# Loads reordered ahead of and behind a skewed distance matrix in DRAM

### Which function is being tuned?

```python
x = x + vmap(align_one)(ctx, layernorm(x))      # per batch b:
#   D = pairwise euclidean distances (77 x 512) of the context and the normalized x
#   R = dynamic time warping cost over D; walk back from the end along the argmin
#   row j of the result = sum of the context rows i with (i, j) on the path
x = x + ffn(layernorm(x))
#   ffn: quantize input to uint8 and weights to int8 per row, linear, relu,
#        quantize again (one scale for the whole tensor), linear
```

### What does the change do?

The whole skewed matrix in DRAM was zeroed before, by nine DMAs; now one DMA zeroes the last 16 rows of 33 of every chunk, and GpSimd clears as much less of the SBUF tile that it reads. The loads of x for batches 4 to 7 stand directly behind it, then both halves of w1 and the biases; before, w1's halves, the last x and the biases stood between other loads and the first two stores of distances. Three of the four loads of path constants move from there to behind the last read of distances. VectorE takes the first maxima of w1 two batches later.

```diff
             load_x(3)
-            sp.dma_start(RAW[:, 0:8, :], w1_v[:, 0:8, :]).then_inc(weights_in[0], 16)
-            load_x(4)
-
             sp.wait_ge(cost_zeroed, 1)
-            for b in range(B):
-                sp.dma_start(cost_dram[b, 0:C * SK * CW].rearrange("(c t) -> c t", c=C),
-                             COST[C * b:C * b + C, :]).then_inc(cost_dram_zeroed, 16)
-            sp.dma_start(cost_dram[:, C * SK * CW:].rearrange("b (o n) -> (b o) n", o=1),
-                         COST[0:B, 0:C * CW]).then_inc(cost_dram_zeroed, 16)
-            load_x(5)
-            load_x(6)
-            sp.dma_start(columns[0:T, :], columns_in[0:T, 0:S]).then_inc(columns_ready, 16)
-            sp.dma_start(bases[0:T, :, :], columns_in[0:T, S:S + 2 * P].rearrange("p (n c) -> p n c", n=2)).then_inc(columns_ready, 16)
-            sp.dma_start(ctx_rows[T:T + 3, :, :], rows_in[:, 0:B * D].rearrange("o (b d) -> o b d", b=B)).then_inc(columns_ready, 16)
+            sp.dma_start(cost_dram.rearrange("b (c z) -> (b c) z", c=C)[:, T * CW:], COST[:, 0:C * CW]).then_inc(cost_dram_zeroed, 16)
+            for b in range(4, B):
+                load_x(b)
+            for h in range(2):
+                sp.dma_start(RAW[:, 8 * h:8 * h + 8, :], w1_v[:, 8 * h:8 * h + 8, :]).then_inc(weights_in[h], 16)
+            with nc.allow_non_contiguous_dma(reason="2048 words, off the critical path"):
+                sp.dma_start(bcol[:, 0:NF], b1.rearrange("(n p) -> p n", p=P)).then_inc(biases_in, 16)
+                sp.dma_start(bcol[:, NF:NF + K], b2.rearrange("(n p) -> p n", p=P)).then_inc(biases_in, 16)
             sp.wait_ge(cmean_zeroed, 1)
             sp.dma_start(cmean_store[T:T + 3, 0:B * B // 2], rows_in[:, B * D:B * D + B * B // 2]).then_inc(columns_ready, 16)
-            sp.wait_ge(cost_dram_zeroed, 16 * (B + 1))
+            sp.wait_ge(cost_dram_zeroed, 16)
...
-                if b == 0:
-                    load_x(7)
-                    with nc.allow_non_contiguous_dma(reason="2048 words, off the critical path"):
-                        sp.dma_start(bcol[:, 0:NF], b1.rearrange("(n p) -> p n", p=P)).then_inc(biases_in, 16)
-                        sp.dma_start(bcol[:, NF:NF + K], b2.rearrange("(n p) -> p n", p=P)).then_inc(biases_in, 16)
-                if b == 1:
-                    sp.dma_start(RAW[:, 8:16, :], w1_v[:, 8:16, :]).then_inc(weights_in[1], 16)
                 if b >= 1:
                     read_costs(b - 1)
             read_costs(B - 1)
+            sp.dma_start(columns[0:T, :], columns_in[0:T, 0:S]).then_inc(columns_ready, 16)
+            sp.dma_start(bases[0:T, :, :], columns_in[0:T, S:S + 2 * P].rearrange("p (n c) -> p n c", n=2)).then_inc(columns_ready, 16)
+            sp.dma_start(ctx_rows[T:T + 3, :, :], rows_in[:, 0:B * D].rearrange("o (b d) -> o b d", b=B)).then_inc(columns_ready, 16)
...
-            g.memset(COST, 0.0).then_inc(cost_zeroed, 1)
+            g.memset(COST[:, 0:C * CW], 0.0).then_inc(cost_zeroed, 1)
...
-                for n in {3: [0], 4: [1], 5: [2], 6: [3], 8: [4], 9: range(5, 12)}.get(b, []):
+                for n in {5: [0], 6: [1], 7: [2], 8: [3, 4], 9: range(5, 12)}.get(b, []):
                     w1_max(n)
```

### Where does the old version spend its time?

How to read it: one execution, slowest core, us unless ns; L and a number is a source line. 1 busy time by engine, 2 the same in 40 slices (tenths; PEclk the granted TensorE clock), 3 DMA queues, 4 the chain that set the end, 5 groups by cost and what they waited for, 6 DMA issues and landing times.

```text
span 518.1 us, 6418 instructions
## 1 busy us (share of the span) xinstructions
PE 398.8 (77%) x1877; PEld 188.9 (36%) x1898; DVE 394.3 (76%) x1289; ACT 328.8 (63%) x474; POOL 157.3 (30%) x132
## 2 busy tenths in 40 slices
PE   2989784893312344689989999999989999999592
PEld 2655351221101121343334444444434444444230
DVE  5899966499999998668759986766776976865154
ACT  2556448569930344457658888888979957754360
POOL 2035343000000000040059100000000799999377
PEclk9999977555555555569989999999999999999887
DMA  8997955100063000027716767100020879898814
GB/s 275 336 337 139 202 65 66 33 1 2 1 259 116 0 2 0 1 82 297 291 82 274 295 271 296 81 0 1 1 81 1 361 266 376 300 373 306 331 58 162
DMA packets 34075, 83.17 MB, mean 161 GB/s; under 512 B 15523, under 2 KB 15856, under 8 KB 27053
## 3 DMA queue, kind: packets, MB, share of 16 engines
q1 hardware_dynamic: 33520, 82.86, 46.3%
q10 hardware_dynamic: 528, 0.00, 0.0%
HBM read 45.77 MB, written 36.46 MB: 159 GB/s over the span
## 4 chain that ended last, share of the span: by engine, by line
PE 35%; issue 13%; DMA 13%; DVE 13%; ACT 11%; SPq 8%; POOL 6%; ACTq 0%; POOLq 0%; DVEq 0%
PE bank L1283 22%; DMA cost_dram<-big 5%; POOL w1q_store L492 4%; DVE big L917 4%; PE bank L1170 4%; PE bank L1217 4%; SPq L329 3%; DMA xq_store<-in_L_ffn_w 3%; ACT xq_store L577 2%; POOL w1q_store L487 2%; ACT big L683 2%; DMA b_dram<-aff 2%; DVE part L891 2%; DMA big<-h_dram 1%; PE bank L1264 1%
## 5 line engine op out<-in xcount | busy, mean ns | idle before, releaser
L1283 PE MATMUL bank<-xq_store,w1q_store 128*128 (+1 forms) x502 | 113.1, 383 | 1.5 <-DVE xq_store L1026 0.9
L665 ACT ACTIVATE big<-bank,aff 128x512 f32<-128x512 f32 x128 | 99.6, 778 | 20.3 <-PE bank L1283 8.4
L1334 PE MATMUL bank<-w2q_store,xq_store 128*128 128x512 bf16 x440 | 98.9, 384 | 7.6 <-DVE xq_store L1074 7.0
L487 POOL TENSOR_TENSOR w1q_store<-w1q_store,ctx_rows 128x512 f32<-128x512 f32 x32 | 50.9, 1624 | 130.1 <-DMA ctx_rows<-b_dram 118.1
L1074 DVE TENSOR_SCALAR xq_store<-big 128x2048 bf16<-128x2048 f32 (+1 forms) x35 | 55.7, 1613 | 28.6 <-ACT big L683 28.3
L1043 DVE TENSOR_REDUCE hmax<-big 128x1 f32<-128x2048 f32 x30 | 68.0, 2281 | 11.8 <-ACT big L665 11.7
L683 ACT ACTIVATE big<-big,magic,qsc 128x2048 f32<-128x2048 f32 (+1 forms) x35 | 65.1, 1935 | 17.9 <-DMA big<-h_dram 15.4
L1283 PEld LDWEIGHTS bank<-xq_store,w1q_store 128*128 128x128 bf16 x512 | 49.9, 99 | 59.2 <-issue 3.4
L1334 PEld LDWEIGHTS bank<-w2q_store,xq_store 128*128 128x128 bf16 x448 | 43.7, 98 | 62.6 <-DVE xq_store L1074 10.0
L470 POOL TENSOR_SCALAR big<-big,limits 77x512 f32<-77x512 f32 x7 | 6.5, 934 | 145.0 <-DVE limits L946 135.0
L1195 PE MATMUL bank<-walked,walk 128*128 128x1 bf16 x91 | 17.0, 186 | 42.4 <-DVE big L917 42.4
(11 more groups left out here) (174 smaller groups left out, 641.7 us busy)
## 6 DMA issues: line engine op xcount, KB each, us to landing
h_dram<-big SPq DMA_DIRECT2D x16, 1024.0 KB, 3.8
big<-h_dram SPq DMA_DIRECT2D x16, 1024.0 KB, 7.7
x_dram<-big SPq DMA_DIRECT2D x8, 1024.0 KB, 3.9
w1q_store<-x_dram SPq DMA_DIRECT2D x8, 1024.0 KB, 5.2
big<-in_x SPq DMA_DIRECT2D x7, 1024.0 KB, 12.9
out<-w1q_store SPq DMA_DIRECT2D x7, 1024.0 KB, 5.0
xq_store<-in_L_ffn_w SPq DMA_DIRECT2D x2, 2048.0 KB, 16.7
xq_store<-in_L_ffn_w SPq DMA_DIRECT2D x1, 4096.0 KB, 14.1
```

The lines of the kernel that those rows point to most:

```text
L487: g.tensor_tensor(XB[:, odd, q, :], XB[:, odd, q, :], b2row, ALU.add).then_inc(x2_biased, 1)
L665: a.activation(H[n % 4][:, f, :], bank[f % 6][:, :], ACT.Relu, bias=aff[:, 1, f:f + 1], scale=aff[:, 0, f:f + 1]).then_inc(hidden_ready, 1)
L1283: last = t.matmul(bank[f % 6][:, :], W1[:, k, f * P:f * P + P], tokens(k), start=(k == 0), stop=(k == K - 1))
L1334: last = t.matmul(bank[4 * odd + q][:, :], HQ[:, odd, f, q * P:q * P + P], W2[:, f, :], start=(f == 0), stop=(f == NF - 1))
```

### How long did it take before?

| | |
|---|---|
| time, median of 3 | 520.67 us (518.74 to 543.64) |
| the profiled execution's own time | 519.94 us |
| its span in the profile | 518.1 us |
| PE busy | 398.8 us (77%) |
| DVE (VectorE) busy | 394.3 us (76%) |
| ACT (ScalarE) busy | 328.8 us (63%) |
| POOL (GpSimd) busy | 157.3 us (30%) |
| DMA | 83.17 MB, mean 161 GB/s |

### What happened to the run time?

Slower: a run takes 1.5% more time than it did.

The changed kernel takes 528.84 us (median) against 520.53 us before, measured side by side: a ratio of 1.0149, 95% interval 1.0119 to 1.0179, that is 7.8 us more (6.2 to 9.3). The profiled execution spans 528.3 us. Executions that ran under a lower TensorE clock occur with most versions and are left out of all ratios, so a median beside a ratio may lie off it; the trace of the third experiment is of such an execution, and is read only up to 166 us, where its granted clock is no lower than the changed kernel's.

The account below looks back on a forecast made before the run. The prediction took VectorE's walk as the bound, starting behind two nearly equal chains, ScalarE's ending last. ScalarE's chain 7 us late and the rest unchanged gave 520.7 + 7, written as 527.5 us, range 520 to 533 us.

Parts of the forecast that it names:

- Two chains ahead of the walk: Before VectorE's walk, distances and ScalarE chains nearly equal; ScalarE's ended last, so the distances' chain gives at most 0.65 us.
- The constants some 12 us behind the last distances: SyncE's queue: store landing 7.2 us, issues 1.5 us, constant landing 3.4 us; constants near 99.5 us if distances came as before.
- A new stand at the first reuse of a distance buffer: VectorE wants the buffer near 46 us, first store lands near 53 us: some 7 us stand; distances net 2 to 3 us earlier.
- the 4.01 us that goes: VectorE's stand at 68.54 us disappears, 4.01 us, as no load stands between the stores of distances any more.
- ScalarE 7 us late: Constants come near 97 us, so ScalarE's chain runs 7 us late and the end moves with it, the rest unchanged.
- The reason given for the late first store: SyncE's queue: all weights and biases stand ahead of the first store of distances, issued near 46 us, landing near 53 us.
- The way to the other side: First store lands in time, distances end 11 us or more earlier, constants before 89 us: about 519 us; no separate chance given.

Follow-up runs that it names:

- the third experiment: The changed kernel with the two loads of biases alone moved behind the path constants: 527.85 us, ratio 1.0137 to the kernel before.

### Why was the prediction right?

The main cause of the measured 7.8 us (6.2 to 9.3) is the move of three path constants behind the last read of distances. ScalarE waits for them before it splits the context and rounds w1, and w2 is loaded only behind that: ScalarE stood 10.82 us for them in the changed kernel, and VectorE then stood 10.31 us for w2, early in the walk. With this move alone, made in the kernel before, the ratio was 1.0163 (1.0109 to 1.0216); with this move alone taken back from the changed kernel it was 1.0056 (0.9992 to 1.0120).

- Two chains ahead of the walk, and ScalarE's the longer one. Before, VectorE stood 0.65 us for w2, so the prediction gave the distances' chain no more than that to win. After, the stand for w2 was 10.31 us: the time won there was waited away. With the constants early again that stand was gone, and the distances' chain ended last, so the two are nearly equal.
- The constants some 12 us behind the last distances. The prediction added 7.2 us for the last store, 1.5 us of issues and 3.4 us of landing, taken from a 1 KB constant. The trace shows 5.90, 1.19 and 4.61 us, with 0.08 us to the waiting instruction: 11.78 us. Two terms were off by more than a microsecond and cancelled each other, which is luck. For the landing a 1 KB load had stood in for one of 48 KB into three partitions that was issued right behind three others; which of these made it longer was not tried.
- A new stand at the first reuse of a distance buffer, about 7 us, against the 4.01 us that goes. The first store was forecast to be issued near 46 us and landed near 53 us; it was issued at 43.76 us and had landed by 50.45 us, and the stand was 6.27 us. The 4.01 us went as forecast. The last distances came 1.96 us earlier, forecast 2 to 3. That this is the balance of the two stands is not shown: with the constants moved alone there is no new stand, and the last distances came 2.02 us earlier as well; with everything but that move they came 1.39 us later than before. Traces differ by some 2 us before such an edit can act (the issue of w1 began at 19.97, 22.20 and 22.49 us in three kernels that are the same up to there), so a hit within a microsecond is in part luck.
- ScalarE 7 us late, and the end with it. ScalarE came 7.30 us late, w2 6.65 us, the second layer 6.63 us, and the time is 7.8 us longer by the ratio. (The prediction's sum, 520.7 + 7, is 527.7 and not 527.5 us, and its 49.70 us is the end of the biases' issue alone, as the second half of w1 was issued at 50.57 us before; neither matters to the result.) In the profiled pair the second layer itself was 3.6 us longer (387.69 us to the end at 528.3, against 381.06 to 518.1). With the constants moved alone it took 136.9 us, as before (137.0), although everything came as late; with all of the change but that move it took 137.4 us (381.63 to 519.0). So neither part lengthens it by itself. The executions of the changed kernel that count in its ratio spanned 525.3 to 528.3 us, and the profiled one is among the longest, so the 3.6 us may be scatter; that is not shown.
- The reason given for the late first store, that weights and biases alike stand ahead of it, is settled in part. With the biases moved behind the constants the store's buffer came free 1.27 us earlier than in the changed kernel, in a trace whose loads of w1 had begun 2.52 us later, and the time did not measurably change (ratio 1.0137 against 1.0149). So the biases have a share. The stand of 3.07 us that was left fits a wait behind w1, whose second half landed some 3.4 us ahead of the store, but no run moved w1, and how large each share is stays open.
- The way to the other side, distances 11 us or more earlier, did not come: they came 1.96 us earlier.

One expectation behind the prediction missed. With the constants early the changed kernel was to be 2 us faster than the kernel before, and it was not: the last distances came at 88.92 us against 87.53 us before, and VectorE had stood 7.73 us for the first store. All that the change does besides the constants is worth nothing that these runs can measure.

### What carries over to other kernels?

Before a small load is moved out of the way, find the first instruction that waits for it on any engine, and what that engine feeds next: here the wait stood on ScalarE at 90 us, 128 us ahead of the constants' first use on the paths, and 279 KB that came late cost 1.5% through a 4 MB load behind them. Where two chains meet within a microsecond, speeding the shorter one wins nothing, and delaying the longer one costs nearly the whole delay (6.65 of 7.30 us here). What stands ahead of a store in its queue counts, and not only when the store is issued: issued at 34.60 us behind w1, the first store freed its buffer 14.6 us later, and issued at 43.76 us, 6.7 us later. And before two single traces are compared to a microsecond or two, look how far apart they are ahead of the edit: here it was up to 2.5 us.

### What did the runs show of the hardware?

The issue of a load can take far longer than its size suggests. The 2 KB of the second bias, each time right behind the 8 KB of the first, kept SyncE's queue 8.53 us when both stood behind 4 MB of weights, and 3.39 us when both stood behind the constants.

A 48 KB load into three partitions landed 4.61 us after its issue, right behind loads of 190, 154 and 77 KB; a 1 KB constant near the start of the kernel took 3.4 us.
